# Moving the projection of z from the second stage of a Mamba block into its scan stage

## The edit

The projection of z (its matmuls, and its bias on ScalarE) is made in the scan stage beside that of x, in two halves, and z is stored to memory in place of the transposed input. The second stage reads z with y and the convolved x, applies Silu from ScalarE's table to the whole tile in one instruction, and multiplies. The sigmoid of r becomes (1 + tanh(r/2))/2; the factor one half goes into the square of k. The stacked operand has two slots in place of four, so its fills are issued later. The weights of z are loaded at the start.

```diff
-        stack = sb("stack", [P, GR, B * E + B * N], F32R)
+        stack = sb("stack", [P, 2, B * E + B * N], F32R)
 ...
                 if k == 0:
                     sp.wait_ge(s_ul, (B + 1) * (tile + 1))
-                need(sp, s_dbx, SLOTS * (tile - 1) + 4 * k + 4)
+                else:
+                    need(sp, s_dbx, SLOTS * tile + 4 * (k - 2) + 4)
 ...
             def body(i, par):
-                if inside(i, 0):
-                    fill_stack(i, 3)
 ...
                 if inside(i, 0):
                     load_c(i, 1)
+                    fill_stack(i, 2)
 ...
                 if inside(i, 0):
                     load_c(i, 2)
+                    fill_stack(i, 3)
 ...
+                if inside(i, 2):
+                    sp.wait_ge(s_z, EG * (i + 3))
+                    sp.dma_start(z_d[bass.ds((i + 2) * P, P), :], z[:, :, :].rearrange("p e n -> p (e n)")).then_inc(s_z_st, 16)
                 if inside(i, 1):
+                    load_c(i + 1, 0)
                     fill_stack(i + 1, 1)
-                    fill_stack(i + 1, 2)
 ...
# ScalarE, scan stage
+                def move_z(half):
+                    act.wait_ge(s_z_ps, 2 * f1 + half + 1)
+                    if half == 0:
+                        need(act, s_z_st, 16 * f1)
+                    for e in (2 * half, 2 * half + 1):
+                        sc.activation(z[:, e, :], p_cb[half][:, (e % 2) * 256:(e % 2) * 256 + 256], ACT.Identity, bias=z_b[:, e:e + 1]).then_inc(s_z, 1)
 ...
                     if c == 4 and soon:
                         move_xin(0)
                         move_xin(1)
+                        move_z(0)
                     if c == 5:
                         if now:
                             split_u(0)
                             split_u(1)
                         if soon:
                             conv_tap()
+                            move_z(1)
# TensorE, scan stage
+                def z_proj(half):
+                    if half == 0:
+                        if inside(i, 1):
+                            pe.wait_ge(s_bc, 2 * (f2 + 1))
+                        else:
+                            pe.wait_ge(s_xnt, DT2 * (f1 + 1))
+                    else:
+                        pe.wait_ge(s_xin, EG * (f1 + 1))
+                    for e in (2 * half, 2 * half + 1):
+                        for k in range(DT2):
+                            ins = te.matmul(p_cb[half][:, (e % 2) * 256:(e % 2) * 256 + 256], w_z[:, k, e * P:(e + 1) * P],
+                                            xnT[:, k, :], start=(k == 0), stop=(k == DT2 - 1))
+                    ins.then_inc(s_z_ps, 1)
 ...
                         if soon:
                             in_proj(0)
                             in_proj(1)
+                            z_proj(0)
                         if old:
                             gather_y(2, 0, 8)
                     if c == 5:
                         if now:
                             turn_u()
+                        if soon:
+                            z_proj(1)
                         if old:
                             gather_y(2, 8, N)
# second stage, ScalarE
-                sc.activation(sig_r[u % 2][:, :, :].rearrange("p b d -> p (b d)"), p_r[:, :], ACT.Sigmoid).then_inc(s_sr, 1)
+                sc.activation(th_r[u % 2][:, :, :].rearrange("p b d -> p (b d)"), p_r[:, :], ACT.Tanh, scale=0.5).then_inc(s_sr, 1)
 ...
-            def sigmoid_z(u):
-                need(act, s_gate, EG * (u - 1))
-                for e in range(EG):
-                    act.wait_ge(s_z_ps, 2 * u + e // 2 + 1)
-                    sc.activation(sig[u % 2][:, e, :], p_z[:, e * W:(e + 1) * W], ACT.Sigmoid, bias=z_b[:, e:e + 1]).then_inc(s_sig, 1)
+            def silu_z(u):
+                act.wait_ge(s_ld_y[u % 3], 48 * (u // 3 + 1))
+                sc.activation(z[u % 3], z[u % 3], ACT.Silu).then_inc(s_gate, 1)
 ...
+                if has(j + 3):
+                    silu_z(j + 3)
                 if has(j - 1):
-                    sigmoid_r(j - 1)
+                    tanh_r(j - 1)
                 if has(j + 3):
-                    sigmoid_z(j + 3)
+                    weigh_xc(j + 3)
                 if has(j):
                     square_k(j)
-                if has(j + 3):
-                    weigh_xc(j + 3)
# second stage, TensorE
                 if has(j):
                     turn_xf(j)
-                if has(j + 3):
-                    z_proj(j + 3)
-                if has(j):
-                    k_proj(j)
                 if has(j + 2):
                     out_proj(j + 2)
                 if has(j):
+                    k_proj(j)
+                if has(j):
                     r_proj(j)
                     v_proj(j)
# second stage, VectorE
-            def make_gate(u):
-                need(dve, s_ygT, u)
-                for e in range(EG):
-                    dve.wait_ge(s_sig, EG * u + e // 2 * 2 + 2)
-                    v.scalar_tensor_tensor(out=gate[:, e, :], in0=p_z[:, e * W:(e + 1) * W], scalar=z_b[:, e:e + 1],
-                                           in1=sig[u % 2][:, e, :], op0=ALU.add, op1=ALU.mult).then_inc(s_gate, 1)
 ...
-                v.tensor_tensor(res[u % 2][:, :, :].rearrange("p b d -> p (b d)"), p_v[:, :],
-                                sig_r[u % 2][:, :, :].rearrange("p b d -> p (b d)"), ALU.mult).then_inc(s_rv, 1)
+                v.scalar_tensor_tensor(out=res[u % 2][:, :, :].rearrange("p b d -> p (b d)"), in0=th_r[u % 2][:, :, :].rearrange("p b d -> p (b d)"),
+                                       scalar=1.0, in1=p_v[:, :], op0=ALU.add, op1=ALU.mult).then_inc(s_rv, 1)
```

More of the change, by code:

```diff
@@ L28, in need, with mamba_scan_phase @@
         eng.wait_ge(sem, value)
-def mamba_scan_phase(nc, x, xn1_d, xnt_d, y_d, xc_d, c_d, w, arenas, ident, buf):
+def mamba_scan_phase(nc, x, xn1_d, z_d, y_d, xc_d, c_d, w, arenas, ident, buf):
     B, L, D = x.shape
@@ L73, in mamba_scan_phase @@
         w_in = sb("w_in", [P, DT2, E])
+        w_z = sb("w_z", [P, DT2, E])
         w_dt = sb("w_dt", [P, EG, E])
@@ L77, in mamba_scan_phase @@
         in_b = sb("in_b", [P, EG])
+        z_b = sb("z_b", [P, EG])
         dt_b = sb("dt_b", [P, EG])
@@ L106, in mamba_scan_phase @@
         yo = sb("yo", [P, EG, B * T])
+        z = sb("z", [P, EG, B * T])
         c_sb = sb("c_sb", [N, B * T])
@@ L118, in mamba_scan_phase @@
         inj = sb("inj", [P, B, ST])
-        zeros = work[:, 0:GR * B * N].rearrange("p (k n) -> p k n", k=GR)
+        zeros = work[:, 0:2 * B * N].rearrange("p (k n) -> p k n", k=2)
         xnT = work[:, 0:DT2 * B * T].rearrange("p (d n) -> p d n", d=DT2)
@@ L130, in mamba_scan_phase @@
         p_c = ps("p_c", [P, 512])
-        p_ab, p_ca = [p_a, p_b], [p_c, p_a]
+        p_ab, p_ca, p_cb = [p_a, p_b], [p_c, p_a], [p_c, p_b]
         s_w, s_const, s_ident, s_mask, s_aexp, s_zero_b = (sem(n) for n in ("s_w", "s_const", "s_ident", "s_mask", "s_aexp", "s_zero_b"))
@@ L136, in mamba_scan_phase @@
         s_xn1, s_rec, s_xn2 = (sem(n) for n in ("s_xn1", "s_rec", "s_xn2"))
-        s_xn1_st, s_xnt_st = sem("s_xn1_st"), sem("s_xnt_st")
+        s_xn1_st = sem("s_xn1_st")
+        s_z_ps, s_z, s_z_st = sem("s_z_ps"), sem("s_z"), sem("s_z_st")
         s_xnt_ps, s_xnt, s_xin_ps, s_xin, s_halo = (sem(n) for n in ("s_xnt_ps", "s_xnt", "s_xin_ps", "s_xin", "s_halo"))
@@ L175, in _ @@
                 (in_b[:, :], w["in_bx"]),
+                (w_z[:, :, :], w["in_wT"][:, E:2 * E].rearrange("(k p) e -> p k e", p=P)),
+                (z_b[:, :], w["in_bz"]),
                 (dt_b[:, :], w["dt_b"]),
@@ L213, in fill_stack @@
                     for dst, src in (
[L214 to L217, removed]
+                        (stack[hh, k % 2, :], stage_hi[rows, :]),
+                        (stack[hl, k % 2, 0:B * E], stage_hi[rows, 0:B * E]),
+                        (stack[hl, k % 2, B * E:], b_lo[rows, :]),
+                        (stack[lh, k % 2, :], stage_lo[rows, :]),
                     ):
@@ L230, in body @@
                     load_c(i, 1)
+                    fill_stack(i, 2)
                 if inside(i, 2):
-                    sp.wait_ge(s_xn1, 2 * (i + 3))
+                    sp.wait_ge(s_xn2, 2 * (i + 3))
                     sp.dma_start(xn1_d[:, bass.ds((i + 2) * T, T), :].rearrange("b t d -> t b d"), xt[:, :, :]).then_inc(s_xn1_st, 16)
-                    sp.wait_ge(s_xnt, 2 * (i + 3))
-                    sp.dma_start(xnt_d[bass.ds((i + 2) * P, P), :], work[:, 0:DT2 * B * T]).then_inc(s_xnt_st, 16)
                 if inside(i, 3) and inside(i, 2):
@@ L269, in load_second_stage @@
                 load_weights(sp, buf, w, E)
-                sp.wait_ge(s_xnt_st, 16 * 3)
+                sp.wait_ge(s_z_st, 16 * 3)
                 sp.wait_ge(s_xc_st, 16 * 3)
@@ L273, in load_second_stage @@
                 sp.wait_ge(s_xn1_st, 16 * 3)
[L274 to L278, removed]
+                for u in range(3):
```

(105 more changed lines are left out.)

2 lines of the change are left out of this document (removed).

## What the kernel has to compute

```python
xn = layernorm(layernorm0(x), in_alpha, in_bias)
x_in, z = split(xn @ in_proj_w.T + in_proj_b)        # 512 channels each
x_conv = silu(causal_conv4(x_in) + conv_b)
Bm, Cm = split(x_conv @ x_proj_w.T + x_proj_b)       # 16 states each
delta = clip(softplus(x_conv @ dt_proj_w.T + dt_b), 1e-4, 10)
# per step: h = exp(clip(delta*A, -10, 0))*h + delta*Bm*x_conv; every 16 steps h is bounded to norm 10
y = (sum_n Cm*h + D*x_conv) * silu(z)
x = x + layernorm(xn0 + y @ out_proj_w.T + out_b, alpha, bias)
f = layernorm0(x)                                    # then mixed with the token before: xr, xk
x = x + sigmoid(xr @ W_r.T) * (relu(xk @ W_k.T)**2 @ W_v.T)
```

## Where the time went without the edit

| | |
|---|---|
| time, median of 3 | 1572.66 us |
| the profiled execution: time, span | 1572.6 us, 1570.7 us |
| granted TensorE clock, mean | 0.853 |
| PE busy | 1182.8 us (75%) |
| DVE (VectorE) busy | 1325.0 us (84%) |
| ACT (ScalarE) busy | 975.9 us (62%) |
| POOL (GpSimd) busy | 746.6 us (48%) |
| DMA | 127.55 MB, mean 81 GB/s |

### One profiled run, no edit

The page is one execution under the profiler, slowest core; times in us unless marked ns, Lnnn a source line. Parts: engine busy times, 40 slices in busy tenths (PEclk is TensorE's granted clock), DMA queues, the critical chain, the costliest instruction groups (busy, mean ns, idle before and its releaser), DMA issues. The chain is left out here.

```text
span 1570.7 us, 19994 instructions
## 1 busy us (share of the span) xinstructions
PE 1182.8 (75%) x5440; PEld 968.9 (62%) x5440; DVE 1325.0 (84%) x2124; ACT 975.9 (62%) x2452; POOL 746.6 (48%) x427
## 2 busy tenths in 40 slices
PE   2463969596959595959595969595968696799986
PEld 1342757474748484848484848474747585677775
DVE  2589898998989898989989989899998865788885
ACT  3866665757575766666666666666656313777774
POOL 0036556564647474747474747464656651111110
PEclk8765889887979697979796969797979798999998
DMA  2233232313131314141314141414140453344410
GB/s 78 54 89 60 71 77 67 80 63 82 62 82 61 95 47 95 47 95 47 101 42 103 40 112 31 115 27 115 21 109 17 106 174 117 129 156 153 151 51 27
DMA packets 80225, 127.55 MB, mean 81 GB/s; under 512 B 22160, under 2 KB 44304, under 8 KB 80144
## 3 DMA queue, kind: packets, MB, share of 16 engines
q1 hardware_dynamic: 80144, 126.67, 29.8%
HBM read 71.04 MB, written 29.62 MB: 64 GB/s over the span
## 5 line engine op out<-in xcount | busy, mean ns | idle before, releaser
L313 POOL TENSOR_TENSOR sb_decay<-sb_decay,sb_c_ring 128x1024 f32<-128x1024 f32 x254 | 593.0, 2356 | 515.2 <-DVE sb_inj L888 515.2
L901 DVE TENSOR_TENSOR_SCAN sb_decay<-sb_decay,dbx 128x1024 f32<-128x1024 f32 x256 | 571.5, 2274 | 14.2 <-issue 0.4
L626 PE MATMUL p_y<-sb_decay,sb_ident 128*128 128x256 f32 x1920 | 454.6, 395 | 10.8 <-ACT sb_yo L445 10.8
L463 ACT ACTIVATE sb_decay<-sb_dt,sb_a_neg 128x256 f32<-128x256 f32 x1024 | 426.7, 495 | 0.0
L626 PEld LDWEIGHTS p_y<-sb_decay,sb_ident 128*128 128x128 f32 x1920 | 374.7, 198 | 70.9 <-ACT sb_yo L445 13.7
L562 PE MATMUL dbx<-sb_bd,sb_stack 48*128 48x256 f32 x1024 | 190.5, 321 | 227.2 <-DVE sb_decay L901 215.7
L562 PEld LDWEIGHTS dbx<-sb_bd,sb_stack 48*128 48x128 f32 x1024 | 148.2, 206 | 275.3 <-DVE sb_decay L901 241.5
L472 ACT ACTIVATE sb_sq<-sb_decay 128x64 f32<-128x64 f32 x256 | 78.4, 306 | 348.3 <-DVE sb_decay L901 347.8
L804 DVE TENSOR_SCALAR sb_decay<-sb_decay 128x1280 f32<-128x1280 f32 (+1 forms) x192 | 170.3, 887 | 22.1 <-ACT sb_decay L463 22.1
L575 PE MATMUL p_a<-sb_xconv,sb_w_dt 128*128 128x256 f32 x256 | 92.7, 525 | 70.9 <-DVE sb_xconv L765 70.9
L575 PEld LDWEIGHTS p_a<-sb_xconv,sb_w_dt 128*128 128x128 f32 x256 | 64.5, 264 | 89.3 <-DVE sb_xconv L765 39.6
(11 more groups left out here) (126 smaller groups left out, 1631.9 us busy)
## 6 DMA issues: line engine op xcount, KB each, us to landing
sb_c_ring<-c_d SPq DMA_DIRECT2D x128, 256.0 KB, 4.2
sb_stack<-sb_stage_hi SPq DMA_DIRECT2D x128, 66.0 KB, 2.4
sb_stack<-sb_stage_lo SPq DMA_DIRECT2D x128, 66.0 KB, 2.4
xc_d<-sb_xconv SPq DMA_DIRECT2D x16, 512.0 KB, 2.6
sb_stack<-sb_stage_hi SPq DMA_DIRECT2D x128, 64.0 KB, 2.3
y_d<-sb_yo SPq DMA_DIRECT2D x16, 512.0 KB, 3.0
sb_decay<-xc_d SPq DMA_DIRECT2D x16, 512.0 KB, 3.7
sb_decay<-y_d SPq DMA_DIRECT2D x16, 512.0 KB, 4.6
```

Of the source, the lines that this page charges most:

```text
L313: pl.tensor_tensor(h, h, cc, ALU.mult).then_inc(s_p, 1)
L463: ins = sc.activation(decay[1 - par][:, :, :, m * CH:(m + 1) * CH], dt[:, e, :].rearrange("p (b c t) -> p b c t", b=B, t=CH), ACT.Exp, sca ...
L626: ins = te.matmul(p_y[:, 0:B * T], ident[:, :], decay[1 - par][:, :, :, m * CH:(m + 1) * CH], start=(n == 0), stop=(n == N - 1))
L901: v.tensor_tensor_scan(hh, hh, dbx[:, b, :], 0.0, ALU.mult, ALU.add).then_inc(s_scan, 1)
```

## On the chip

The kernel now needs 0.54% more time.

The changed kernel takes 1582.18 us, the median of 7 runs (1576.67 to 1586.56), against 1572.66 us before: a ratio of 1.0054, 95% interval 1.0043 to 1.0066. It is half a per cent slower, and its runs spread over 10 us where those of before spread over 3 us. The profiled execution took 1577.7 us, at the low end of that spread; its span of 1575.9 us is 5.2 us longer than that of before.

The account below looks back on a forecast made before the run. VectorE was taken as the bound: almost without a pause in the scan stage, fullest engine in the second. Minus 28, plus 13, plus 4 gave minus 11, so 1562 us, range 1547 to 1577.

Parts of the forecast that it names:

- 28 less in the second stage: Second stage: gate instructions leaving VectorE save 26 us over 16 tiles; with a shorter lead-in, an estimated 28 us.
- 13 more in the scan stage: Scan stage: VectorE waits about 0.9 us a tile for dbx matmuls, about 13 us in 14 to 15 tiles.
- 4 more at the start: Start: 0.52 MB more weights load before any engine begins, at most 7.7 us, probably 4.
- The way to slower that it named: Scan stage: lower-clock matmuls, both halves delaying; 3 us a tile, about 44 us, giving 1593 us; slower overall had chance 0.18.
- a slack of 1.13 us in chunk 4: Scan stage: dbx matmuls done at 743.19, needed by VectorE at 744.32; 1.99 us added against this slack.
- the four gate instructions, 1.66 us a tile: Second stage: these leave VectorE, the fullest engine, and each tile's period was to fall by the full 1.66 us.
- the old wait of 1.6 us a tile: Second stage: VectorE's wait for ScalarE's copy of the transposed tile, 9.8 us in six tiles, expected to stay.
- its two ends: Second stage: a shorter lead-in, without projection, sigmoid and gate before the first product, raised the 26 us saving to 28.
- The second half of the projection: Scan stage: this half, 1.99 us, comes before a long stretch of VectorE work and should be hidden.
- the moves on ScalarE: Scan stage: four added moves, about 0.84 us for two, fall where ScalarE waits for the scan; expected hidden.
- The ring of two: Scan stage: two slots for the stacked operand, with later fills, taken as free.
- TensorE did not limit the changed kernel's second stage: Second stage: TensorE's projection also goes, but TensorE was not taken as the limit there.

## Looking back

### Why the prediction was wrong

The forecast was a gain of 11 us (28 less in the second stage, 13 more in the scan stage, 4 more at the start), a time of 1562 us in a range of 1547 to 1577. Measured: 1582.18 us, 0.54% slower. By the profiled runs the scan stage took 7.6 us more than forecast, the second stage gave 7.7 us less and the start took 0.9 us more. The way to slower that it named, the added matmuls at the lower clock and both halves holding up the scan, 3 us a tile, is not what came about: in all 13 tiles from 195 us on each added half took 1.89 us, only the first one held up the scan, and VectorE waited 2.0 us a tile on average. What ran at the lower clock, in 9 of these tiles, was the old projection of x ahead of them.

**The main cause: the first half of z's projection stands in front of matmuls that VectorE waits for.** In chunk 4 of a tile it delays the gather of y and, behind that, the matmuls that make dbx, the input of the next chunk's scan, by 1.89 us. VectorE's waits for those, over 13 tiles, went from 4.5 to 26.3 us in the profiled runs, and the scan stage got 20.6 us longer. With that half cut to one matmul of 16 columns, so that half of z is not computed, and all else kept, the scan stage lost 17.8 of these, the waits fell to 8.3 us and the kernel took 1566.19 us. With both halves done in full but moved, with their moves on ScalarE, to the end of chunk 6, behind the last gather, the waits were 3.1 us and the kernel took 1558.40 us, 0.9908 of the time before (0.9886 to 0.9930). So the place costs, not the amount of work.

**The step that failed: a slack of 1.13 us in chunk 4, read from one tile.** The prediction set 1.99 us of added matmuls (they took 1.89) against this slack and got 0.9 us a tile, 13 us in all. In tiles like the one it read that was about right: 0.70 us. But in 6 of 13 tiles of the kernel before, the first half of the projection of x in chunk 4 already ran wholly or in part at 1.2 GHz in place of 2.4: it took 2.9 to 3.7 us where the other tiles take 1.99, with a granted clock of 0.57 (966 to 970 us) against 1.00, and VectorE already waited 0.6 to 0.9 us. There was no slack there, and the whole 1.89 us were added: 0.79 became 2.66 us. From the tiles of before alone the sum would have been 6 x 1.9 + 7 x 0.7 = 16 us. The rest came because after the change 9 of 13 tiles were of the slow kind, and one waited 4.0 us. Why there were more of them was not settled. It is not the amount of TensorE's work: with the first half cut 9 tiles were slow too, and with both halves at the end of chunk 6 only 4. The Trainium skill (TensorE: Matmul & The Clock Gate, "What's actually happening") says that the clock follows how busy TensorE has been and has two levels; the two lengths of the same eight matmuls, 1.99 and 3.60 us, agree with the two levels. How busy it had been does not tell a slow tile (966 us) from a fast one (735 us) in the trace before: in the 10 us ahead of each, TensorE ran the same matmuls in the same order without a pause, at a granted clock of 0.99 to 1.00.

**The second term that was too large: 28 us from the second stage; it gave 20.3 us.** That the four gate instructions, 1.66 us a tile, came off the limiting engine was right, and the old wait of 1.6 us a tile stayed. But the period fell by 1.06 us only, from 14.18 to 13.12 us. From the first to the last gated product the stage gave 14.1 us, where 15 periods at 1.66 us are 25; its two ends gave 6.2 us against 2 forecast, which by luck made up for some of this. Two small costs, 0.30 and 0.31 us, filled the place of the gate.
- VectorE's product of the normalised tile with alpha now runs while GpSimd adds beta, and takes 0.98 in place of 0.68 us. With that addition cut to 2 of 256 columns it took 0.68 us, and the period was 12.82 us. The Trainium skill (SBUF — State Buffer, "Who interferes with whom") says that a VectorE instruction with two SBUF inputs contends with a GpSimd instruction that reads SBUF; the trace agrees, with 0.30 us.
- VectorE waits 0.31 us for the tanh of r, which comes after a table load and the Silu on ScalarE; the gate used to fill this time. The wait was gone when the tanh came first, but that order needs a third table load and has a period of 13.56 us, so what the wait alone costs the period was not measured; it is about what is left of 1.66 less 1.06 less 0.30.

**What held.** The start came 4.9 us later (4 forecast); with both halves at the end of chunk 6 it came 1.9 us later. The second half of the projection and the moves on ScalarE were hidden: VectorE's waits for ScalarE's squares were 27.7 us before and 26.4 after (60 to 1270 us), and in the 13 tiles it did not wait for dbx at chunk 6. The ring of two was free: alone on the kernel before it took 1573.12 us, a ratio of 1.0001 (0.9991 to 1.0011). TensorE did not limit the changed kernel's second stage, but by little: in the run with the short first half, where the matmuls of y's projection took 6.64 us in a tile at a granted clock of 0.55, every other period of the later ones was 14.18 us.

**The spread.** The profiled run of the changed kernel (1577.7 us) lies at the low end of its runs. Two runs that differ from it only in the second stage had scan stages of 1232.9 us each against its 1229.7, with 10 slow tiles and 29.7 us of waits against 9 and 26.3. That the spread of 10 us comes from the number of slow tiles fits these, but was not shown for the slowest runs, which have no trace.

### What to carry to other kernels

Slack in front of a consumer must be read over many tiles, not from one: if the producer's clock changes from tile to tile, the slack does too, and what is added is paid in full wherever there is none. When work is moved into another stage, put it where nobody yet waits for what stands behind it; here that was worth 24 us (1582.18 against 1558.40) for the same work. And when an instruction is taken off the limiting engine, look at what its neighbours will now meet: what it hid, and what runs beside them.

### What was not expected of the hardware

- The order of two functions decides the number of table loads. With the Silu ahead of the tanh a steady tile had two loads of 1.28 us; with the tanh first it had three, and the period rose to 13.56 us. So the set loaded for the Silu also served the tanh, but the one loaded for the tanh did not serve the Silu. The Trainium skill (ScalarE: Activation LUTs, "Table sets: the hidden batching unit") lists tanh in two sets and names none with Silu. The Trainium skill (ScalarE: Activation LUTs, "What ACT_TABLE_LOAD costs") gives about 1283 ns for a load; the rows show 1283.
- With less work TensorE ran at a lower clock. In the steady second stage (1400 to 1480 us) its granted clock was 1.00 before and 0.91 after z's matmuls had left, and one matmul of y's projection took 459 ns on average in place of 379, although this instruction was not changed. TensorE was busy for 73.01 of these 80 us before and 65.79 after. The order of its matmuls changed as well, so which of the two lowered the clock is not shown.
